# Other column splits for the V and score matmuls of a graph attention layer

**Profiler page.** The page is one execution under the profiler, slowest core; times in us unless marked ns, Lnnn a source line. Parts: engine busy times, 40 slices in busy tenths (PEclk is TensorE's granted clock), DMA queues, the critical chain, the costliest instruction groups (busy, mean ns, idle before and its releaser), DMA issues.

```text
span 876.1 us, 13883 instructions
## 1 busy us (share of the span) xinstructions
PE 863.5 (99%) x4898; PEld 786.9 (90%) x4898; DVE 608.5 (69%) x1590; ACT 496.7 (57%) x947; POOL 652.1 (74%) x481
## 2 busy tenths in 40 slices
PE   9989999999999999999999999999999999999996
PEld 5879989898998989989899998989989899998996
DVE  3866767767676776677767676776677767677676
ACT  5654655646565564655646565564655546566453
POOL 3998687877878788687877868878687787877531
PEclk9999999999999999999999999999999999999999
DMA  8151624526243361624516243361523617244141
GB/s 311 45 184 50 201 72 132 174 70 201 91 159 106 106 203 54 191 76 133 178 65 201 97 148 118 99 196 66 187 79 122 191 54 212 97 133 133 40 142 49
DMA packets 46869, 113.10 MB, mean 129 GB/s; under 512 B 5200, under 2 KB 5200, under 8 KB 42576
## 3 DMA queue, kind: packets, MB, share of 16 engines
q1 hardware_dynamic: 46800, 112.22, 39.5%
HBM read 78.64 MB, written 33.55 MB: 128 GB/s over the span
## 4 chain that ended last, share of the span: by engine, by line
PE 95%; POOL 4%; DVE 0%; DMA 0%; issue 0%; ACT 0%; POOLq 0%
PE vs_psum L445 29%; PE vs_psum L461 20%; PE vs_psum L436 19%; PE q_psum L436 14%; PE out_psum L478 3%; PE out_psum L473 3%; PE out_psum L481 3%; POOL t_sum L685 1%; POOL t_lo L690 1%; POOL s_lo L701 1%; POOL x_lo L661 1%; PE q_psum L358 0%; PE out_psum L358 0%; DMA wqk_raw<-wqkT 0%; PE q_psum L352 0%; PE out_psum L476 0%
## 5 line engine op out<-in xcount | busy, mean ns | idle before, releaser
L661 POOL TENSOR_TENSOR x_lo<-xT_raw,x_hi 128x1024 fp32r<-128x1024 f32 x62 | 148.2, 2402 | 83.5 <-ACT x_hi L522 61.9
L566 ACT ACTIVATE x_rows<-x_rows,shift,rstd 128x512 f32<-128x512 f32 x127 | 103.6, 816 | 148.2 <-DVE shift L878 146.8
L690 POOL TENSOR_TENSOR t_lo<-t_sum,t_hi 128x1024 fp32r<-128x1024 f32 x62 | 148.7, 2410 | 37.4 <-ACT t_hi L530 37.4
L445 PE MATMUL vs_psum<-moving_hi,x_hi 128*128 128x384 f32 x512 | 171.7, 335 | 0.0
L445 PE MATMUL vs_psum<-moving_lo,x_hi 128*128 128x384 f32 x512 | 171.5, 335 | 0.0
L445 PE MATMUL vs_psum<-moving_hi,x_lo 128*128 128x384 f32 x512 | 171.5, 335 | 0.0
L461 PE MATMUL vs_psum<-moving_hi,x_hi 128*128 128x256 f32 x512 | 143.7, 281 | 1.5 <-DVE moving_lo L896 1.5
L461 PE MATMUL vs_psum<-moving_hi,x_lo 128*128 128x256 f32 x512 | 144.5, 282 | 0.0
L461 PE MATMUL vs_psum<-moving_lo,x_hi 128*128 128x256 f32 x512 | 144.3, 282 | 0.0
L696 POOL TENSOR_TENSOR moving_lo<-tmp,moving_hi 128x512 fp32r<-128x512 f32 (+1 forms) x96 | 119.4, 1267 | 19.9 <-ACT moving_hi L543 19.8
L707 POOL TENSOR_TENSOR rstd<-var_eps,minus_half 128x1 f32<-128x1 f32 x128 | 72.4, 566 | 74.6 <-DVE var_eps L873 74.6
(11 more groups left out here) (120 smaller groups left out, 1991.5 us busy)
## 6 DMA issues: line engine op xcount, KB each, us to landing
xT_raw<-xT SPq DMA_DIRECT2D x32, 1024.0 KB, 5.3
x_rows<-rows SPq DMA_DIRECT2D x128, 256.0 KB, 3.8
y_rows<-x_rows SPq DMA_DIRECT2D x128, 256.0 KB, 2.8
adj<-adjT SPq DMA_DIRECT2D x32, 256.0 KB, 4.2
wqk_raw<-wqkT SPq DMA_DIRECT2D x4, 512.0 KB, 5.1
w_raw<-w SPq DMA_DIRECT2D x1, 1024.0 KB, 10.1
```

The costliest lines, as they stand in the source:

```text
L445: mm = nc.tensor.matmul(vs_psum[:, E % 2, V0:V0 + LEFT], data[:, slot, i, E % PACK, :], mov[:, i, 0:3, :], start=(n == 0), stop=(n == 3 * ...
L566: nc.scalar.activation(x_rows[:, E % RING, :], x_rows[:, E % RING, :], ACT.Identity, bias=shift[:, c:c + 1], scale=rstd[:, c:c + 1]).then_ ...
L661: nc.gpsimd.tensor_tensor(x_lo[:, g % 3, 2 * part:2 * part + 2, :, :], xT_raw[:, 2 * part:2 * part + 2, :, :], f32(x_hi[:, g % 3, 2 * part ...
L690: nc.gpsimd.tensor_tensor(t_part(t_lo, u, g, 2 * part), t_sum[:, 2 * part:2 * part + 2, :, :], f32(t_part(t_hi, u, g, 2 * part)), ALU.subt ...
```

**Starting point.**

| what | value |
|---|---|
| time, median of 3 runs | 877.95 us |
| the profiled execution: its own time / its span | 877.97 / 876.1 us |
| TensorE matmul busy | 863.5 us, 99% |
| weight load busy (overlaps matmul) | 786.9 us, 90% |
| VectorE / ScalarE / GpSimd busy | 69% / 57% / 74% |
| chain that ended last, by engine | PE 95%, POOL 4% |
| chain, by line | L445 (left) 29%, L461 (right) 20%, L436 (product) 33%, L473 to L481 (attend) 9% |
| L445, three forms of 128x384, x512 each | 335 ns mean of one |
| L461, three forms of 128x256, x512 each | 281 to 282 ns mean of one |

**Task.**

```
# x: 128 x 128 x 512 float32, adj: 128 x 128 x 128 int32, three 512 x 512 weights
output = einsum('bni,io->bno', x, weight)
q = einsum('bni,io->bno', x, wq)
k = einsum('bni,io->bno', x, wk)
alpha = einsum('bno,bmo->bnm', q, k)
alpha = maximum(alpha, 0) * (adj != 0)
alpha = softmax(alpha, axis=1)
return layernorm(x + einsum('bnm,bmo->bno', alpha, output))
```

**Patch.**

`left(E)` now covers V's 512 columns with three matmuls a chunk. `right(E)` covers the scores alone with two: x_hi over q's high and low parts side by side (256 columns), and x_lo over q's high part (128 columns), which is accumulated into the first half of the same PSUM area. The high and low tiles become halves of one tile, so that one access pattern reaches both. ScalarE copies the second half of the scores to SBUF (`copy_scores`), VectorE adds it to the first half, and the mask follows. ScalarE's split of V no longer waits for the scores.

```diff
     CH = D // P
     N = PACK * P
     assert D == 512 and CH == 4 and FREE == CH * N and GROUPS % 2 == 0
-    LEFT = 3 * P
     ELEMENTS = GROUPS * PACK
     UNITS = [[0]] + [[g, g + 1] for g in range(1, GROUPS - 1, 2)] + [[GROUPS - 1]]
...
         m_lo = sb("m_lo", [P, CH, D], F32R)
         s_hi = sb("s_hi", [P, 4, 2, 2 * P], F32R)
         s_lo = sb("s_lo", [P, 4, 2, 2 * P], F32R)
-        moving_hi = sb("moving_hi", [P, CH, 12, P], F32R)
-        moving_lo = sb("moving_lo", [P, CH, 12, P], F32R)
+        moving = sb("moving", [P, 2, CH, 12, P], F32R)
+        moving_hi, moving_lo = moving[:, 0, :, :, :], moving[:, 1, :, :, :]
         x_hi = sb("x_hi", [P, 3, CH, PACK, P], F32R)
         x_lo = sb("x_lo", [P, 3, CH, PACK, P], F32R)
         T_BASE = at[0]
...
         vs_psum = psum("vs_psum", [P, 2, 2 * N])
         q_psum = psum("q_psum", [P, 2, N])
         out_psum = psum("out_psum", [P, 2, D])
-        V0, S0 = P, P + D
+        V0, S0 = 0, D
         exps = q_psum[:, :, 0:P]
...
         right_summed = sem("right_summed")
         v_hi_done = sem("v_hi_done")
         v_lo_done = sem("v_lo_done")
+        scores_copied = sem("scores_copied")
+        scores_added = sem("scores_added")
         alpha_done = sem("alpha_done")
         neg_max_done = sem("neg_max_done")
         exps_done = sem("exps_done")
...
                 mm.then_inc(product_done, 1)
             def left(E):
                 slot, n = E // PACK % 3, 0
                 for i in range(CH):
                     for data, mov in ((x_hi, moving_hi), (x_hi, moving_lo), (x_lo, moving_hi)):
-                        mm = nc.tensor.matmul(vs_psum[:, E % 2, V0:V0 + LEFT], data[:, slot, i, E % PACK, :],
-                                              mov[:, i, 0:3, :], start=(n == 0), stop=(n == 3 * CH - 1))
+                        mm = nc.tensor.matmul(vs_psum[:, E % 2, V0:V0 + D], data[:, slot, i, E % PACK, :],
+                                              mov[:, i, 0:4, :], start=(n == 0), stop=(n == 3 * CH - 1))
                         n += 1
                 mm.then_inc(left_summed, 1)
             def right(E):
                 slot, n, q, u = E // PACK % 3, 0, q_block(E), unit_of(E // PACK)
                 first = u > 0 and E == elements(u)[0]
                 for i in (0, 2, 3, 1) if first else range(CH):
...
                         pe.wait_ge(c_lo_done, 6 * u)
                     if first and i == 1:
                         pe.wait_ge(c_lo_late, 2 * u)
-                    for data, mov in ((x_hi, moving_hi), (x_hi, moving_lo), (x_lo, moving_hi)):
-                        mm = nc.tensor.matmul(vs_psum[:, E % 2, V0 + LEFT:S0 + P], data[:, slot, i, E % PACK, :],
-                                              mov[:, i, 3:q + 1:q - 3, :], start=(n == 0), stop=(n == 3 * CH - 1))
-                        n += 1
+                    nc.tensor.matmul(vs_psum[:, E % 2, S0:S0 + 2 * P], x_hi[:, slot, i, E % PACK, :],
+                                     moving[:, 0:2, i, q, :], start=(n == 0), stop=(n == CH - 1), skip_group_check=True)
+                    mm = nc.tensor.matmul(vs_psum[:, E % 2, S0:S0 + P], x_lo[:, slot, i, E % PACK, :],
+                                          moving_hi[:, i, q, :], start=False, stop=(n == CH - 1), skip_group_check=True)
+                    n += 1
                 mm.then_inc(right_summed, 1)
             def attend(E):
...
             def split_v(E):
                 act.wait_ge(left_summed, E + 1)
+                nc.scalar.activation(v_hi[:, E % 2, :], vs_psum[:, E % 2, V0:V0 + D], ACT.Copy).then_inc(v_hi_done, 1)
+            def copy_scores(E):
+                reached(act, exps_done, E - 1)
                 act.wait_ge(right_summed, E + 1)
-                act.wait_ge(alpha_done, E + 1)
-                nc.scalar.activation(v_hi[:, E % 2, :], vs_psum[:, E % 2, V0:V0 + D], ACT.Copy).then_inc(v_hi_done, 1)
+                nc.scalar.activation(alpha[:, E % 2, :], vs_psum[:, E % 2, S0 + P:S0 + 2 * P],
+                                     ACT.Copy).then_inc(scores_copied, 1)
             def exponentials(E):
                 c = E % COLS
...
                     split_c(u, 1, 11)
                     if more:
                         split_t(2 * u + 1, 1)
+                copy_scores(here[0])
                 split_v(here[0])
                 exponentials(here[0])
                 split_probs(here[0])
                 for e, E in enumerate(here[1:], 1):
+                    copy_scores(E)
                     if e >= 4:
                         normalise(here[e - 4])
                     exponentials(E)
...
             def mask_scores(E):
                 if E % PACK == 0:
                     dve.wait_ge(mask_done, E // PACK + 1)
-                dve.wait_ge(right_summed, E + 1)
+                dve.wait_ge(scores_copied, E + 1)
+                nc.vector.tensor_tensor(vs_psum[:, E % 2, S0:S0 + P], vs_psum[:, E % 2, S0:S0 + P], alpha[:, E % 2, :],
+                                        ALU.add).then_inc(scores_added, 1)
+                dve.wait_ge(scores_added, E + 1)
                 nc.vector.scalar_tensor_tensor(alpha[:, E % 2, :], vs_psum[:, E % 2, S0:S0 + P], 0.0,
                                                f32(adj[:, E // PACK % 2, E % PACK * P:(E % PACK + 1) * P]),
                                                ALU.max, ALU.mult).then_inc(alpha_done, 1)
```

**Outcome.** Slower: a run takes 2.1% more time than it did.

The changed kernel takes 896.43 us (median of 4 runs, 895.03 to 896.69) against 877.72 us before (median of 4, 877.49 to 878.12): the ratio is 1.0212, 95% interval 1.0199 to 1.0225, so it is slower by 18.7 us, about 2%. It was forecast at 899.5 us, in a range of 871.5 to 912.

The account below looks back on a forecast made before the run. TensorE, busy 99% of the span, was taken to set the time: a chunk goes from 0.877 to 0.921 us, times 512 chunks +22 us, with nothing added for VectorE and ScalarE. Predicted 899.5 us, range 871.5 to 912.

Parts of the forecast that it names:

- TensorE's occupation sets the time, chunk by chunk: Whole kernel: TensorE, busy 99% of the span and carrying 95% of the chain of waits, sets the time over 512 chunks.
- The columns stay at 1,920 a chunk, and the four wider matmuls keep their pace: V and scores: 1,920 columns a chunk in five matmuls, three of 512 at 0.228 us, one of 256 at 0.118.
- The narrow matmul cannot hide the next load: 128-column score matmul: 0.062 us by slope, too short to hide the next weight load, so put at 0.118 us.
- the two bounds that were worked out (0.095 and 0.118): Float32 weight load at full pace: 0.095 us longer than a bfloat16 one, and at most the 0.118 that 256 columns hide.
- A chunk goes from 0.877 to 0.921 us, +22 us: V and scores on TensorE: each chunk costs 0.044 us more, times 512 chunks, +22 us.
- The copy and the addition add nothing: VectorE and ScalarE: one small instruction an element each, put at nothing; probabilities are wanted a whole V product later.
- The 0.81 us that VectorE had idle ahead of a mask: VectorE ahead of the mask: 0.81 us idle, given as a reason to add nothing for the small instructions.
- A load that hides after all (872 us): Strongest rival, narrow matmul at 0.062 us: chunk 0.866, 6 us less in all, 872 us; faster overall given 0.25.
- a 128-column matmul at plain float32's pace (950 us): Slow-side rival, narrow matmul at 0.215 us: chunk 1.017, +72 us, 950 us; chance 0.17.

**Why the kernel is slower, and why the prediction was right.**

The main cause: in these traces TensorE loads the weights of the next matmul only under the one ahead, and the new 128-column score matmul (the narrow one, 0.06 us of columns) is too short for a 128-wide float32r load of 0.11 us. The matmul behind it waits about 0.05 us. With the same change but a load of half width behind the narrow matmul, 15.7 of the 18.7 us are gone (880.69 us against 896.43), and a pair of 256 and 128 columns falls from 0.233 to 0.18 us. Added up over the traces, V and scores took 452.5 us before, 471.0 after, and 450.3 with the half-width load.

*TensorE's occupation sets the time, chunk by chunk.* Right. TensorE is 99% busy in both kernels; the distance between elements went from 4.21 to 4.34 us, and between units of eight elements from 52.74 to 53.89 us. Sixteen times 1.15 is 18.4 us, nearly the whole loss.

*The columns stay at 1,920 a chunk, and the four wider matmuls keep their pace: 3 x 0.228 us for 512 columns and 0.118 for 256.* Right, and with it the small gain from one matmul fewer: a matmul's distance to the next is its columns at 2.4 GHz and 0.01 to 0.015 us (0.118 for 256 columns, where 256 / 2.4 is 0.107). A 512-column matmul took 0.228 us after the change too, except V's first one, which stands behind a narrow one and took 0.277 on average.

*The narrow matmul cannot hide the next load, so it is worth 0.118 us and not 0.062.* Right in mechanism, and slightly large. The bound of 0.118 came from the 256-column matmul, which does hide a load; the exposed load takes 0.108 us on average, from its start to the next load's, so between the two bounds that were worked out (0.095 and 0.118). The pair takes 0.233 us, which leaves 0.115 for the narrow one. With 256 columns in that matmul the kernel takes only 4.8 us more, so more than four fifths of the columns saved were worth nothing; with the load of the narrow matmul itself halved it takes 896.09 us, no change. The Trainium skill, "TensorE: Matmul & The Clock Gate", section "LDWEIGHTS (loading the stationary operand)", gives a load columns / 1.2 ns, an estimated 107 ns for 128; the 0.108 us of this trace agree. The Trainium skill, same page, section "Weight-path perf modes — Fast Weight Load (FWL) and DoubleRow", has fast weight load off for FP32 weights; the bfloat16 and float32 loads at the start of the kernel before, 0.15 and 0.34 us, agree. TensorE went at half its later pace under both: float32 loads were 0.85 us apart there and 0.43 later, and bfloat16 matmuls of 512 columns took 0.43 us each, where float32r ones take 0.228 later. At full pace a float32r load is recorded at 0.19 us, just as a float32 one.

*A chunk goes from 0.877 to 0.921 us, +22 us.* Direction right, 3.3 us too large by the total of 18.7. The stretches of one element give (0.88 + 2.78) / 4 = 0.915 us, which is +0.038 and 19 us. The term that was sized too large is the narrow matmul's: 0.115 us in three chunks of an element, and 0.06 and the 0.05 that V's first matmul loses in the fourth, where 0.118 was put. (877.95 + 22 is 899.95 us; the forecast had 899.5.)

*The copy and the addition add nothing.* This step missed. Without them the kernel takes 893.92 us, 2.5 us less. The 0.81 us that VectorE had idle ahead of a mask was read in the middle of a unit, where it was enough (4.34 us an element with or without them). But each unit starts with the scores of two elements in a row, and there the first element's low probabilities stand behind the second one's addition: TensorE loses about 0.1 us there in most units and 0.19 in one, and a unit takes 53.89 in place of 53.76 us. That the total came out near the forecast all the same is in part luck: the three matmuls of `attend` take 0.68 us in place of 0.70 with the new split, with the side work or without. Added up over the traces `attend` took 88.4 us before, 86.5 with the change but no side work, and 88.6 with both, so a gain that was not forecast and a cost that was put at nothing cancel. Why the three matmuls became faster, these runs do not show.

*The rivals.* A load that hides after all (872 us) and a 128-column matmul at plain float32's pace (950 us) both fell: the former is what the half load comes near to (880.69 us, with one load of four still exposed and the side work still there, which then costs more: the first `attend` of most units takes 1.02 us in place of 0.79). For the latter the narrow matmul would have to take 0.215 us, where 0.06 us lie between its start and the next one's with a half load behind it. The 0.215 was read off the kernel's float32 loads, which are 0.43 us apart at full pace; that a 512-column float32 product takes two of them stands in the trace, where four such matmuls have eight loads.

**What to carry to other kernels.**

Price a row of float32r matmuls with changing weights by the larger of a matmul's columns and the next matmul's weight load, pair by pair; sums of columns or of loads mislead. So cut columns such that each piece is at least as long as a load (here three matmuls of 384 and three of 256 columns hid every load, while three of 512, one of 256 and one of 128 took 0.04 us a chunk more). Before calling a small instruction on another engine free, look at the place where its slack is least, such as the first elements of a stage, and not in the steady middle. And when TensorE is made faster there, expect the wait to grow: with the half-width load it went from 0.1 to 0.3 us in most units.

**What the runs showed of the hardware.**

- A 128-wide float32r weight load behind a 128-column matmul occupies its path for 0.108 us on average (from its start to the next load's, in the kernel after); a 64-wide one is hidden by the 128-column matmul, which takes 0.06 us.
- The next load does not start before the matmul ahead has started, even when the load path is free: with the narrow matmul's own load halved (recorded at 0.14 us in place of 0.19), the distances of load starts were 0.11 and 0.12 us as before.
- A matmul that waits for its weights shows no idle time: its own record gets longer (0.34 in place of 0.28 us), so the busy share stays at 99%.
